# GpSimd's constant set-up moved ahead of most of the first loads

### What does this kernel compute?

```python
q = x @ q_w.T;  kv = x @ kv_w.T;  k, v = kv[..., :64], kv[..., 64:]
# windows of 256 rows, 16 heads
attn = softmax(einsum('bhnwd,bnud->bhnwu', qb, kb) * 64 ** -0.5)
out = einsum('bhnwu,bnud->bhnwd', attn, vb)
x = layernorm(x + out @ proj_w.T + proj_b)
h = silu(x @ (w_gate / 127).T) * (x @ (w_up / 127).T)
x = layernorm(x + h @ (w_down / 127).T)
```

### What was edited?

The constants and the identity are set up, and the warm-up is placed, directly behind the loads of the K/V weights and of the first x chunk. The Q weights, the other seven x chunks, the bias row, the projection weights and the down weights, which stood ahead of the set-up, now follow it in that order. No load and no computation is added or dropped.

```diff
-        for kk in range(DC):
+        def emit_xc0(kk):
             P.dma("gd", f"xc{kk}", lambda g, kk=kk: g.dma_start(
                 xbf_sb[:, kk, :], xfm_d[kk * 128:(kk + 1) * 128, 0:ST]),
                 reads=(), writes=(f"xc{kk}",), note=f"ld xbf st0 k{kk}")
-            if kk == 0:
-                emit_wq(0, 0)
-                emit_wq(0, 1)
+
+        emit_xc0(0)
         XC = tuple(f"xc{k}" for k in range(DC))
-        P.dma("gd", "brp", lambda g: g.dma_start(bbf_sb[:, :], brep_d[0:1, :]),
-              writes=("brep",), note="ld b row")
-        P.dma("gd", "wps", lambda g: g.dma_start(
-            wp_sb[:, :, :], wp_d.rearrange("(k p) f -> p k f", p=128)),
-            writes=("wp",), note="ld wp")
-        P.dma("gd", "wdr", lambda g: g.dma_start(
-            wd_sb[:, :, :], wd_d.rearrange("(k p) f -> p k f", p=128)),
-            writes=("wdres",), note="ld wd")
         def setup_fn(g):
...
         P.op("t", warm_fn, reads=("ident",), writes=("pb0",), note="warmup")
+
+        emit_wq(0, 0)
+        emit_wq(0, 1)
+        for kk in range(1, DC):
+            emit_xc0(kk)
+        P.dma("gd", "brp", lambda g: g.dma_start(bbf_sb[:, :], brep_d[0:1, :]),
+              writes=("brep",), note="ld b row")
+        P.dma("gd", "wps", lambda g: g.dma_start(
+            wp_sb[:, :, :], wp_d.rearrange("(k p) f -> p k f", p=128)),
+            writes=("wp",), note="ld wp")
+        P.dma("gd", "wdr", lambda g: g.dma_start(
+            wd_sb[:, :, :], wd_d.rearrange("(k p) f -> p k f", p=128)),
+            writes=("wdres",), note="ld wd")
```

### Where does the old version spend its time?

How to read it: one execution, slowest core, us unless ns; L and a number is a source line. 1 busy time by engine, 2 the same in 40 slices (tenths; PEclk the granted TensorE clock), 3 DMA queues, 4 the chain that set the end, 5 groups by cost and what they waited for, 6 DMA issues and landing times.

```text
span 1010.4 us, 12340 instructions; the slowest of 8 cores (1002.3 to 1010.5 us)
## 1 busy us (share of the span) xinstructions
PE 808.3 (80%) x4128; PEld 349.6 (35%) x4128; DVE 320.4 (32%) x538; ACT 240.4 (24%) x745; POOL 124.7 (12%) x246
## 2 busy tenths in 40 slices
PE   0056777775898999986788889877698999999996
PEld 0032333332343444432333334323243444443332
DVE  0002877643222221111355555642312221211211
ACT  0002555411212111100433434421212111111111
POOL 3000001000221223320000000000022223320000
PEclk9985998789899999995899989879899999999999
DMA  9911112022443444563111212112344445530122
GB/s 122 286 49 36 23 22 53 1 75 86 152 146 107 145 134 149 156 115 60 40 43 43 52 36 89 65 34 92 125 132 130 125 142 150 157 115 32 63 76 70
DMA packets 47180, 94.12 MB, mean 93 GB/s; under 512 B 5776, under 2 KB 5776, under 8 KB 47120
## 3 DMA queue, kind: packets, MB, share of 16 engines
q0 software_dynamic: 37744, 67.91, 26.5%
q1 hardware_dynamic: 9376, 25.43, 7.7%
HBM read 63.44 MB, written 12.58 MB: 75 GB/s over the span
## 4 chain that ended last, share of the span: by engine, by line
PE 65%; issue 12%; DVE 9%; ACT 7%; DMA 6%; POOL 1%; SPq 0%; DVEq 0%; ACTq 0%; POOLq 0%
PE ps L264 61%; DMA x<-xtm 4%; PE ps L381 3%; ACT pool L349 2%; DVE pool L389 2%; DVE silu L712 2%; ACT r L720 1%; DVE r L712 1%; DMA xbf<-xfm 1%; ACT silu L720 1%; DVE x2s L730 1%; PE ps L255 1%; DVE xbf L456 1%; DVE hbuf L594 1%; ACT lnst L724 0%
## 5 line engine op out<-in xcount | busy, mean ns | idle before, releaser
L264 PE MATMUL ps<-xbf,wuw 128*128 128x512 bf16 x768 | 187.4, 388 | 12.8 <-DVE hbuf L594 12.8
L264 PE MATMUL ps<-xbf,wgw 128*128 128x512 bf16 x768 | 185.2, 385 | 13.7 <-DVE xbf L456 13.7
L264 PE MATMUL ps<-wdres,hbuf 128*128 128x512 bf16 x768 | 186.9, 389 | 7.6 <-PE ps L264 0.3
L594 DVE SCALAR_TENSOR_TENSOR hbuf<-ps,silu 128x512 bf16<-128x512 f32 x96 | 66.4, 692 | 271.7 <-PE ps L264 267.3
L349 ACT ACTIVATE pool<-ps 128x256 bf16<-128x256 f32 x256 | 98.0, 384 | 114.6 <-PE ps L264 89.7
L589 ACT ACTIVATE silu<-ps 128x512 f32<-128x512 f32 x96 | 56.9, 597 | 279.3 <-PE ps L264 279.2
L264 PEld LDWEIGHTS ps<-xbf,wuw 128*128 128x128 bf16 x768 | 76.0, 99 | 107.9 <-issue 21.1
L264 PEld LDWEIGHTS ps<-xbf,wgw 128*128 128x128 bf16 x768 | 75.5, 99 | 108.3 <-issue 22.8
L264 PEld LDWEIGHTS ps<-wdres,hbuf 128*128 128x128 bf16 x768 | 70.7, 99 | 113.8 <-issue 44.6
L564 POOL DMA_DIRECT2D wgw<-wg x96 | 50.8, 530 | 341.3 <-PE ps L264 341.3
L366 DVE SCALAR_TENSOR_TENSOR pool<-pool,rr 128x1024 bf16<-128x1024 bf16 x64 | 78.4, 1225 | 6.7
(11 more groups left out here) (55 smaller groups left out, 359.7 us busy)
## 6 DMA issues: line engine op xcount, KB each, us to landing
wgw<-wg POOLq DMA_DIRECT2D x96, 256.0 KB, 2.6
wuw<-wu POOLq DMA_DIRECT2D x96, 256.0 KB, 2.6
x<-xtm SPq DMA_DIRECT2D x16, 512.0 KB, 3.8
y<-x SPq DMA_DIRECT2D x16, 512.0 KB, 3.1
wdres<-wd POOLq DMA_DIRECT2D x1, 6144.0 KB, 46.9
wqsb<-wq POOLq DMA_DIRECT2D x18, 256.0 KB, 3.8
xbf<-xfm POOLq DMA_DIRECT2D x16, 256.0 KB, 12.7
x2scr<-x2s SPq DMA_DIRECT2D x16, 256.0 KB, 2.2
```

Source lines behind the costliest of these rows:

```text
L264: last = t.matmul(o, l, r, start=st_, stop=sp, tile_position=tpos)
L594: return v.scalar_tensor_tensor(H_sb[:, m, n * 512:(n + 1) * 512], bank(6)[:, 0:512], FS, silu_sb[:, par, n * 512:(n + 1) * 512], ALU.mult ...
```

### What were the times without the change?

| | before |
|---|---|
| time, median of 2 runs | 1012.01 us (1010.62 to 1013.4) |
| profiled execution, its own time | 1013.04 us |
| its span, slowest core | 1010.4 us (all cores 1002.3 to 1010.5) |
| TensorE busy | 808.3 us, 80% |
| VectorE / ScalarE / GpSimd busy | 320.4 / 240.4 / 124.7 us |
| 80 warm-up matmuls | 6.5 us busy, 57.6 us idle before them, released by GpSimd |
| share of the DMA engines, 0 to 57.8 us | 0.97, 195 GB/s |
| 57.8 to 90.6 us | TensorE 24.7 us busy, granted clock 0.66 |

### Did it help?

New time over old: 0.9684, so faster.

The changed kernel takes 0.9684 of the time before (95% interval 0.9657 to 0.9711): a median of 983.0 us over all its runs, the lowest 976.8, against 1014.6 and 1010.6 for the kernel before, run beside it.

What follows compares the result with a forecast made beforehand. The prediction took TensorE's opening to be bound by GpSimd's drain waiting for its outstanding loads. From 1012 us it took 38 for the earlier K/V end and added back 2 for the reload and K copy: 976 us, range 967 to 985.

Steps and rivals of the forecast that it cites:

- The main cause: Opening: GpSimd's drain waits 45.78 us for its outstanding loads, holding identity, warm-up and K/V; moving loads behind it gains about 38 us.
- The way to the other side: GpSimd's set-up: 45.78 us is the first select's fixed cost; K/V about 2 us later, about 1014 us; no separate chance.
- The drain's end: GpSimd's set-up: with only two loads ahead, the drain ends near 10 to 12 us instead of 57.
- The warm-up hides under the loads: TensorE's opening: the warm-up runs under the remaining loads.
- the arrival of x: Opening: nine loads follow the drain, about 3 us restart, last x chunk near 30; K/V ends near 36.5 instead of 74.75.
- The forecast's 15 us: Loads behind the drain: the nine landed over about 15 us behind the first x chunk before the change.
- What would come back: First attention stage: Q weight reload behind the down weights lands near 60, when Q1 wants it; 2 us including K's copy.

### Why was the prediction right, and which term was off?

The prediction was right: 976 us in a range of 967 to 985 was forecast from a kernel that took 1012, and 983.0 us, a ratio of 0.9684, was measured; on 1012 us that ratio gives 980.

**The main cause was named rightly.** GpSimd's set-up writes zeros, then holds in a drain (`g.drain()`), then makes the identity with a select. The drain waits until the loads that GpSimd has handed out have landed, and TensorE's first work, the warm-up, needs the identity. Before the change fourteen loads stood ahead of the drain and GpSimd stood idle for 45.78 us; with the change two do and it is 7.43. With eleven loads ahead it was 19.30 us, with none 0.20. The drain's own record in the trace is 48.5 us long before and 8.8 after, and its second use behind the selects, with no load outstanding, takes 0.46. With all fourteen loads ahead but no drain (the zeros written by VectorE instead), the select ran at 11.02 us instead of 57.10 and the kernel took 0.9624 of its time before; with no load moved, that gives the whole gain. Leaving out only the warm-up gave 998.9 us: K/V then ran as x came, but V's transposes still waited 26.74 us for the identity.

**The way to the other side did not come.** It was that the 45.78 us are a fixed cost of GpSimd's first select, with a time of about 1014 us. The 0.20 us with no load ahead, and a select straight behind a memset of GpSimd where there was no drain, rule it out.

**The drain's end was sized rightly.** Forecast near 10 to 12 us, the select behind it came at 9.8 to 11.2 on the eight cores. The forecast's own rows give a little more, 2.60 + 9.9 = 12.5 for the landing of the first x chunk; with only the K/V weights beside it that chunk took 8.3 us. The warm-up hides under the loads, as was said: it ended at 19.09, and the second x chunk was what the K/V matmuls then waited for, until 21.24.

**The term that was mis-sized is the arrival of x.** The prediction let the nine loads behind the drain land in 18 us, 3 to restart and 15 as before, so that x would be complete near 30 and K/V end near 36.5. On the profiled core x was complete at 34.5, some 22.2 us after the loads resumed at 12.32, and K/V ended at 40.80 (medians of the eight cores 32.6 and 38.9). The opening gave 33.9 us on that core (first score 91.4 to 57.5) and 35.8 as the median of the cores, where 38 were forecast. Of the 22.2 us, 4.9 passed until the first of the nine had landed and 17.3 more until the last. The forecast's 15 us counted from the landing of the first x chunk, which in the kernel before came 10.9 us after the first issue, and so left out most of the queue's slow start. Counted from the first issue, the eleven loads before took 25.9 us up to the last x chunk (1.57 to 27.5), 2.4 us a load, and the nine behind the drain 2.5 us a load, as if the slow start had been paid a second time. Why it is slow no run took apart. That the drain still costs something can be seen: from 3.12 us, when the second load was out, to 12.32 GpSimd started none, and with no drain at all K/V ended at 32.92, or 33.4 as the median of the cores.

**What would come back was named and sized nearly right.** The prediction allowed 2 us for the Q weights of head pair 1, which are loaded a second time into a slot that already holds them, and for K's copy (a transfer of 128 KB on SyncE's queue). The reload was issued at 19.85, landed 45.9 us later behind the down weights, and TensorE waited 1.45 us for it. Attention in the first half became 2.5 us longer, and without the reload it was nearly back at its length (median of the cores 104.8 us, before 104.5, with the reload 107.0). K's copy cost nothing: it took 10.0 us instead of 2.3 and had landed at 51.7, before the scores began at 57.49.

So 38 - 2 = 36 us were forecast, and about 34 - 2.5 = 31 on the profiled core, 35.8 - 2.9 = 33 as the median, are what the trace holds; the timed gain is 32.

### What carries over to other kernels?

On GpSimd, which also hands out loads, a drain was a wait for those loads: look in the profile for an idle stretch with no releaser that ends just behind a landing, ask the drain's own line for its duration, and either put the set-up ahead of the loads or write it so that it needs no drain. Of the four ways tried here, taking the drain away (0.9624) gave more than moving the set-up behind the first two loads (0.9684), and K/V then ended at 32.92 instead of 40.80; moving it ahead of all loads (0.9658) can't be told from either by its time. Once the opening is shorter, a load that was early enough becomes late: look again at every load that is queued behind the big ones, above all at one that only repeats another. Without the drain TensorE still waited 2.60 us for the repeated load; a kernel with neither was not run.

Moving these loads to another queue was not tried: they change the data type on the way, and the Trainium skill, in "DMA: Bandwidth & Descriptors" (SWDGE vs HWDGE vs iDMA), states that a load that does so can only be started by GpSimd. No run here shows it.

### What did the runs show of the hardware that was not expected?

A transfer on SyncE's queue took much longer beside GpSimd's loads. K's copy of 128 KB took 2.3 us before, when no load of GpSimd was running, and 9.2 to 10.4 us on the profiled cores of the changed kernel and of the five others made for this, where it ran beside them; the first tile of x, 512 KB, went from 3.8 us to 22.2 in the changed kernel, though to only 9.7 on one of its eight cores. The Trainium skill, in "DMA: Bandwidth & Descriptors" (Queues, rings and completion order), says that each DMA engine takes turns between the queues that have work for it, a packet at a time. That a small transfer on another queue passes ahead of the down weights, and yet takes four times as long, agrees with it.

The traffic on SyncE's queue seems to reach back to GpSimd's loads, though no run took it away by itself: the down weights took 47.1 us to land before and 48.7 to 49.8 on the profiled cores of the three kernels in which they were issued at about 10 us and K's copy and the tile of x ran beside them; on all eight cores it was 45.9 to 47.9 us before and 48.3 to 51.0 in those three. Where GpSimd's drain stands behind such a load, as in the kernel without the warm-up, it ends later by as much (59.78 us against 57.10). Whether the drain would also wait for a load that SyncE started was not tried.
